# Rebuilding the preparation stage of a fused attention and local-attention kernel, and sending the score maxima to their operand in one transfer

**Profile.** The page is one execution under the profiler, slowest core; times in us unless marked ns, Lnnn a source line. Parts: engine busy times, 40 slices in busy tenths (PEclk is TensorE's granted clock), DMA queues, the critical chain, the costliest instruction groups (busy, mean ns, idle before and its releaser), DMA issues. The chain is left out here.

```text
span 480.6 us, 7779 instructions; the slowest of 8 cores (473.2 to 480.6 us)
## 1 busy us (share of the span) xinstructions
PE 405.2 (84%) x2541; PEld 289.6 (60%) x2541; DVE 335.7 (70%) x797; ACT 219.3 (46%) x463; POOL 251.6 (52%) x223
## 2 busy tenths in 40 slices
PE   1758596969995999999999989998998677887795
PEld 1536274747765767767667767676775334764485
DVE  7585989796869669855858957447002499769974
ACT  2552401341262325454333553353543378877964
POOL 7326000594336817849917959867897645114110
PEclk9997999997997999999999999999999789999999
DMA  7690694000055171046270064090471020001100
GB/s 200 133 204 5 142 208 109 1 0 2 2 120 110 31 159 41 1 99 133 56 162 16 2 131 101 15 206 12 97 232 24 1 57 0 1 2 33 25 0 18
DMA packets 23480, 34.76 MB, mean 72 GB/s; under 512 B 9820, under 2 KB 16486, under 8 KB 21776
## 3 DMA queue, kind: packets, MB, share of 16 engines
q1 hardware_dynamic: 22240, 33.67, 32.3%
q10 hardware_dynamic: 1200, 0.59, 0.5%
HBM read 10.64 MB, written 0.20 MB: 23 GB/s over the span
## 5 line engine op out<-in xcount | busy, mean ns | idle before, releaser
L850 POOL TENSOR_TENSOR psum<-psum,prs 128x712 f32<-128x712 f32 (+2 forms) x96 | 148.4, 1561 | 17.9 <-ACT prs L770 13.8
L770 ACT ACTIVATE prs<-ps 128x712 f32<-128x712 f32 (+2 forms) x128 | 89.1, 697 | 135.7 <-PE ps L624 121.6
L918 DVE TENSOR_REDUCE whole<-ps 128x1 f32<-128x768 f32 (+2 forms) x84 | 80.2, 955 | 34.5 <-PE ps L603 33.3
L847 POOL TENSOR_TENSOR psum<-prs 128x712 f32<-128x712 f32 x16 | 27.7, 1749 | 97.8 <-ACT prs L770 49.6
L622 PE MATMUL ps<-qp,kH 128*128 128x356 f32 (+1 forms) x128 | 46.9, 367 | 7.0 <-issue 2.8
L640 PE MATMUL ps<-prs,cN 128*32 128x356 f32 (+2 forms) x256 | 45.9, 443 | 1.8 <-POOL prs L836 1.7
L640 PE MATMUL ps<-prs,V 128*32 128x356 f32 (+2 forms) x256 | 45.9, 443 | 0.0
L623 PE MATMUL ps<-qp,kp 128*128 128x356 f32 (+1 forms) x128 | 41.1, 321 | 0.0
L624 PE MATMUL ps<-qp,kH 128*128 128x356 f32 (+1 forms) x128 | 41.1, 321 | 0.0
L622 PE MATMUL ps<-qp,kp 128*128 128x356 f32 (+1 forms) x128 | 41.1, 321 | 0.0
L623 PE MATMUL ps<-qp,kL 128*128 128x356 f32 (+1 forms) x128 | 41.1, 321 | 0.0
(11 more groups left out here) (276 smaller groups left out, 942.1 us busy)
## 6 DMA issues: line engine op xcount, KB each, us to landing
kp<-ks SPq DMA_DIRECT2D x48, 256.0 KB, 5.0
qp<-qs SPq DMA_DIRECT2D x32, 192.0 KB, 3.1
qp<-qs SPq DMA_DIRECT2D x32, 96.0 KB, 3.0
wqkv<-in_w_qkv SPq DMA_DIRECT2D x1, 1536.0 KB
f_vO<-f_vN SPq DMA_DIRECT2D x10, 128.0 KB, 2.3
cs<-in_cos_slots SPq DMA_DIRECT2D x4, 256.0 KB, 6.4
wk<-in_w_wink SPq DMA_DIRECT2D x1, 768.0 KB, 9.8
wselk<-in_w_selk SPq DMA_DIRECT2D x1, 768.0 KB, 9.7
```

Of the source, the lines that this page charges most:

```text
L770: act.activation(prs[:, n % NPR, :, lo:], pair(k)[:, :, lo:NQ], ACT.Exp).then_inc(free[k], 1)
L847: pool.tensor_tensor(psum[b][:, e, :, lo:], prs[:, nth(u, 0, e) % NPR, :, lo:], tile[:, :, lo:], ALU.add).then_inc(S(f"summed{e}"), 1)
L850: pool.tensor_tensor(psum[b][:, e, :, lo:], psum[b][:, e, :, lo:], tile[:, :, lo:], ALU.add).then_inc(S(f"summed{e}"), 1)
L918: dve.tensor_reduce(whole[:, n:n + 1], scores[:, 0:2 * w - P], AX.X, ALU.max).then_inc(S("open_keys"), 1)
```

**Timings so far.**

| quantity | before |
|---|---|
| median of 3 runs | 483.21 us (482.76 to 484.09) |
| profiled execution | 482.39 us |
| span of its slowest core | 480.6 us (all cores 473.2 to 480.6) |
| busy TensorE / VectorE / ScalarE / GpSimd | 84% / 70% / 46% / 52% |
| second copy of `yT` on ScalarE (L283) | 11.86 to 12.46 us |
| last of the eight small loads, `wdv`, has landed; first weight transpose (L333) | 14.53 us |
| latent matmuls (L342) begin | 16.22 us |
| last `zk` multiply (L215) | 27.39 to 27.80 us |
| rotation multiplies (L210) on VectorE | first 0.42 us, second 1.48 us, GpSimd's `yTl` subtractions (L254) running beside the second |
| first matmul of the attention (L571) | 36.94 us |

**Reference program.**

```python
# attention layer on x [2, 1024, 128], 16 heads, query and key width 96
nq = rms(x @ w_cq); q = [nq @ w_dq_nope, rope(nq @ w_dq_rope)]
gate = softmax(mean over tokens of x @ w_gate)
ckv = rms(x @ w_ckv); k1 = [ckv @ w_dk_nope, rope(x @ w_krope / 16)]; v1 = ckv @ w_dv
sel = x[sorted top_k(x @ w_imp, 32)]; ks, vs = sel @ w_selk, sel @ w_selv
kw, vw = x @ w_wink, x @ w_winv          # with rope
out = (g0*attn(q,k1,v1, causal) + g1*attn(q,ks,vs) + g2*attn(q,kw,vw, causal)) @ w_proj
# the layer's input is layernorm(x), and x is added to its output; then
# two layers of windowed attention (8 heads of 64, window 64) and gated MLP follow
```

**Patch.** In `prepare`: the weight of the latents (`wlat`) is loaded with a semaphore of its own and its matmuls (unchanged, eight tiles) stand ahead of the weight transposes, no longer behind them. Squares, rotation and scaling read the latents in PSUM (`latents`), and the copies `z` and `zq` are gone. `x` chunks 2 and 3, `yn` and their statistics come late; the diagonal copies (`diagonal`) are the same work in a function. GpSimd's clears of `qp[0]` and `kp[0]` move to the attention block and `cN` moves to VectorE. VectorE copies `V` tiles 5 and 7. Sixteen loads count on a semaphore of the attention, so that the block of `prepare` does not wait for them; the steps that use them do (`qA.1`, `wvo`, `selv`, `selk`, `selw`, and others alike). In the attention, `top_of` has zero columns between the maxima, so that one transfer of 24 rows replaces four of three rows.

```diff
-def prepare(nc, ins, K, late, ps, S):
+def prepare(nc, ins, K, late, ps, S, A):
     NT = 2 * KT
     CH = 4
-    EARLY = 6
+    EARLY = 4
...
-        z = sb("z", [P, KT, LAT])
-        zq = sb("zq", [P, QT, QL])
...
-        small = [(wlat[:], ins["w_lat"]), (cosn[:], ins["cos_keys"]), (cols[:], ins["cols"]), (kx1[QK:, :], ins["key_rows"]),
+        small = [(cosn[:], ins["cos_keys"]), (cols[:], ins["cols"]), (kx1[QK:, :], ins["key_rows"]),
                  (causal[:], ins["causal"]), (wqn[:], ins["w_dq_nope"]), (wdk[:], ins["w_dk_nope"]), (wdv[:], ins["w_dv"])]
-        first = [(wwinv[:], ins["w_winv"]), (wk[:], ins["w_wink"].rearrange("c h d -> c (h d)"))]
+        def query_weights(g):
+            return [(wq[0:QL, g, n, :].rearrange("l (r d) -> l r d", d=HALF), ins["w_q"][:, 4 * g:4 * g + 4, HALF * n:HALF * (n + 1)]) for n in range(3)]
+
         weights = [
-            *[(wq[0:QL, g, n, :].rearrange("l (r d) -> l r d", d=HALF), ins["w_q"][:, 4 * g:4 * g + 4, HALF * n:HALF * (n + 1)]) for g in range(QUADS) for n in range(3)],
-            *[(K["cs"][HALF * r:HALF * (r + 1)], ins["cos_slots"][0:HALF]) for r in range(4)],
+            *[(K["cs"][HALF * r:HALF * (r + 1)], ins["cos_slots"][0:HALF]) for r in range(4)], *query_weights(0),
             (K["res"][:], ins["x_own"].rearrange("(t p) c -> p t c", p=P)),
+        ]
+        later_weights = [
             (late["wproj4"][:], w_proj.rearrange("(g p) c -> p g c", p=P)),
-
+            *query_weights(1), *query_weights(2), *query_weights(3),
             *[(wp[64 * e + VD:64 * e + 2 * VD, :, :], w_proj.rearrange("(p e d) c -> e d p c", e=2, d=VD)[e]) for e in range(2)],
             (late["iota"][:], ins["iota"]), (late["cs2"][:], ins["cos_ranks"]), (late["wselk"][:], ins["w_selk"]), (late["wselv"][:], ins["w_selv"]),
...
+            sp.dma_start(wlat[:], ins["w_lat"]).then_inc(S("wlat_loaded"), 16)
             for dst, src in small:
                 sp.dma_start(dst, src).then_inc(S("small_loaded"), 16)
-            for dst, src in first:
-                sp.dma_start(dst, src).then_inc(S("first_loaded"), 16)
+            sp.dma_start(wwinv[:], ins["w_winv"]).then_inc(S("wwinv_loaded"), 16)
+            sp.dma_start(wk[:], ins["w_wink"].rearrange("c h d -> c (h d)")).then_inc(S("wk_loaded"), 16)
+            for c in range(2, 4):
+                sp.dma_start(x[:, chunk(c), :], x_v[:, chunk(c), :]).then_inc(S(f"x_loaded{c}"), 16)
             for dst, src in weights:
                 sp.dma_start(dst, src).then_inc(S("weights_loaded"), 16)
+            for dst, src in later_weights:
+                sp.dma_start(dst, src).then_inc(A("late_weights"), 16)
             sp.wait_ge(S("weights_loaded"), WEIGHTS)
+
+        def latents(lo, hi, part=slice(2, 6)):
+            return ps[:, part, :].rearrange("p k (e n) -> p (k e) n", e=2)[:, :, lo:hi]
...
+            def values_out(t):
+                dve.wait_ge(S("odd_values"), t // 2 + 1)
+                dve.tensor_copy(V[:, t, :], ps[:, 7, :]).then_inc(S("odd_kept"), 1)
...
-            for g in range(KT // 2):
-                dve.wait_ge(S("lat_full"), g + 1)
-                dve.tensor_copy(z[:, 2 * g:2 * g + 2, :], ps[:, 2 + g, :].rearrange("p (e n) -> p e n", e=2)[:, :, QL:QL + LAT]).then_inc(S("lat_copied"), 1)
-            for j in range(QT):
-                t = KT - QT + j
-                dve.tensor_copy(zq[:, j, :], ps[:, 2 + t // 2, BANK // 2 * (t % 2):BANK // 2 * (t % 2) + QL]).then_inc(S("latq_copied"), 1)
-
-            dve.wait_ge(S("squares"), 1)
...
+            x1, x2 = latents(QL + KVL, QL + KVL + HALF), latents(QL + KVL + HALF, QL + LAT)
+            dve.wait_ge(S("squares"), 2)
...
-            dve.tensor_tensor(zk[:, :, ROPE:], z[:, :, 0:KVL], rrms[:, 0:KT].unsqueeze(2).to_broadcast([P, KT, KVL]), ALU.mult).then_inc(S("zk"), 1)
-            dve.tensor_tensor(zqn[:], zq[:], rrms[:, KT:].unsqueeze(2).to_broadcast([P, QT, QL]), ALU.mult).then_inc(S("zq"), 1)
-
...
+            dve.tensor_tensor(zk[:, :, ROPE:], latents(QL, QL + KVL), rrms[:, 0:KT].unsqueeze(2).to_broadcast([P, KT, KVL]), ALU.mult).then_inc(S("zk"), 1)
+            dve.tensor_tensor(zqn[:], latents(0, QL)[:, KT - QT:, :], rrms[:, KT:].unsqueeze(2).to_broadcast([P, QT, QL]), ALU.mult).then_inc(S("zq"), 1)
+            dve.tensor_tensor(K["cN"][:], latents(QL, QL + KVL), rrms[:, 0:KT].unsqueeze(2).to_broadcast([P, KT, KVL]), ALU.mult).then_inc(S("cN"), 1)
+            diagonal(0, wdk_diag)
+            diagonal(1, late["diag"])
+            for c in range(2, 4):
+                statistics(c)
             for c in range(2):
                 keys = slice(BANK * c, BANK * (c + 1))
                 dve.wait_ge(S("kH1"), c + 1)
                 dve.tensor_tensor(K["kL1"][0:QK, keys], kx1[0:QK, keys], K["kH1"][0:QK, keys].bitcast(F32), ALU.subtract).then_inc(S("kL1"), 1)
-            dve.wait_ge(S("v_full"), KT)
-            dve.tensor_copy(V[:, KT - 1, :], ps[:, 7, :]).then_inc(S("last_values"), 1)
+            values_out(5)
+            for c in range(2, 4):
+                normalise(c)
+            values_out(7)
...
-            for n, tile in enumerate((K["qp"][0], K["kp"][0])):
-                pool.memset(tile[QK:].bitcast(F32), 0.0).then_inc(S("rows_cleared"), 1)
-                pool.wait_ge(S("rows_cleared"), n + 1)
-            pool.memset(K["qp"][0][QK:QK + 2].rearrange("r e a s q -> r (e a) s q")[:, :, 0, :].bitcast(F32), 1.0).then_inc(S("query_rows"), 1)
-            pool.wait_ge(S("query_rows"), 1)
...
-            pool.tensor_tensor(K["cN"][:], z[:, :, 0:KVL], rrms[:, 0:KT].unsqueeze(2).to_broadcast([P, KT, KVL]), ALU.mult).then_inc(S("cN"), 1)
...
-            for c in range(2, 4):
-                act.dma_start(x[:, chunk(c), :], x_v[:, chunk(c), :]).then_inc(S(f"x_loaded{c}"), 16)
...
-            for c in range(2, 4):
-                root_of_variance(c)
+            for c in range(2):
+                keys = slice(BANK * c, BANK * (c + 1))
+                act.wait_ge(S("yT"), c + 1)
+                act.activation(K["yTh"][:, keys], yT[:, keys], ACT.Copy).then_inc(S("yTh"), 1)
+            act.wait_ge(S("lat_full"), KT // 2)
+            act.activation(sqk[:], latents(QL, QL + KVL), ACT.Square).then_inc(S("squares"), 1)
+            act.activation(sqq[:], latents(0, QL)[:, KT - QT:, :], ACT.Square).then_inc(S("squares"), 1)
             act.wait_ge(S("weightsT"), 1)
             act.activation(wqnT[:].rearrange("p g l -> p (g l)"), ps[:, 7, 0:QUADS * QL], ACT.Copy).then_inc(S("wqnT"), 1)
-            act.wait_ge(S("first_loaded"), 16 * len(first))
+            act.wait_ge(S("msq"), 2)
+            inverse_root(msq[:], ln_msq[:], rrms[:], "rrms", 0)
+            values_out(0)
+            values_out(1)
+            act.wait_ge(S("wk_loaded"), 16)
             for n in range(3):
                 act.activation(by_head(K["wkh"], n), part_of(wk, n), ACT.Copy).then_inc(S("wkh"), 1)
...
+            values_out(2)
+            values_out(3)
...
-            for t in range(EARLY, KT - 1):
-                values_out(t)
+            values_out(4)
+            for c in range(2, 4):
+                root_of_variance(c)
+            values_out(6)
...
+            pe.wait_ge(S("wlat_loaded"), 16)
...
                 if t == 0:
-                    pe.wait_ge(S("first_loaded"), 16 * len(first))
+                    pe.wait_ge(S("wwinv_loaded"), 16)
+                if t == 1:
                     pe.wait_ge(S("wqnT"), 1)
                 if t >= 2:
-                    pe.wait_ge(S("v"), t - 1)
-                pe.matmul(ps[:, 7 * (t % 2), :], yT[:, P * t:P * (t + 1)], wwinv[:], start=True, stop=True).then_inc(S("v_full"), 1)
+                    pe.wait_ge(S("odd_kept" if t % 2 else "even_kept"), t // 2)
...
-        whole, last, top_of = (sb(n, [P, 4 * QT]) for n in ("whole", "last", "top_of"))
-        mT = sb("mT", [4 * QT, P], F32R)
+        whole, last = (sb(n, [P, 4, QT]) for n in ("whole", "last"))
+        top_of = sb("top_of", [P, 4, 2, QT])
+        mT = sb("mT", [8 * QT, P], F32R)
...
-            key_rows(0)
-            sp.wait_ge(S("rows_cleared"), 2)
-            key_rows(1)
+            for b in range(2):
+                sp.wait_ge(S("rows_cleared"), b + 1)
+                key_rows(b)
...
-                    for e in range(2):
-                        for a in range(2):
-                            n = QT * (2 * e + a)
-                            if u == 1:
-                                sp.wait_ge(S("rows_set"), 1)
-                            sp.dma_start(qp[b][QK:QK + 1, e, a, HI, :].bitcast(F32).rearrange("x (j p) -> x j p", p=P),
-                                         mT[n:n + QT, :].bitcast(F32)).then_inc(S(f"maxrows{b}"), 16)
+                    if u < 2:
+                        sp.wait_ge(S("rows_set"), u + 1)
+                    rows = qp[b][QK:QK + 1].rearrange("x e a s q -> x (e a s q)").bitcast(F32)
```

(98 more changed lines are left out.)

**Forecast.** Preparation was taken as bounded by VectorE's compute chain and the load queue, with TensorE the chain after the first exponent scores. Savings of 3.5 + 1.2 = 4.7 us took 483.2 to 478.5 us, range 475.5 to 481.6.

**Effect.** Faster: a run takes 3.0% less time than it did.

The kernel took 468.40 us (467.16 to 469.41), against 482.99 us for the kernel before beside it: a ratio of 0.9697 (95% interval 0.9664 to 0.9730), 14.6 us faster. The profile's page is of core 6 now, with a span of 465.4 us; the eight cores lie between 462.8 and 465.4. The rows here are of core 1, which was the page's core before.

What follows compares the result with a forecast made beforehand.

Steps and rivals of the forecast that it cites:

- its sum, 3.5 + 1.2 = 4.7 us: Whole kernel: 3.5 us from an earlier attention start plus 1.2 us from one maxima transfer, giving 483.2 - 4.7 = 478.5 us.
- Step one: Preparation: with its compute and load bounds both attacked, the attention starts near 33.5 us instead of 36.94, 3.5 us sooner.
- the forecast start of 33.5 us: End of preparation: the attention was to start near 33.5 us instead of 36.94.
- near 12.5: Preparation's compute chain: latent matmuls start when yT is copied, near 12.5 us instead of 16.22, about 4 us sooner.
- The forecast tail: End of VectorE's preparation work: with cN, statistics, normalising and value copies there, its last copy at 32 to 33 us.
- idle work that only moves: GpSimd's clears, about 7 us, move to where it is idle; second pair's key rows are sent about 1 us later.
- VectorE's longer tail: End of preparation: VectorE's added work, slowed beside GpSimd (0.42 us multiplies took 1.48), might end no sooner than 36.4 us.
- the way to the other side: VectorE's longer tail, plus late-weight transfers delaying the attention's first placements by 2 us: about 485 us; chance of slower 0.04.
- Step two: Preparation's loads: 2 MB of late weights no longer hold the block; the loads still awaited land near 22 us.
- Step three: Maxima before the first exponent scores: four transfers hold the queue 2.85 us, TensorE idles 2.77; one transfer saves some 1.2.
- later pairs hardly wait on it: Maxima transfer in later pairs of the attention: hardly any waiting on it, so no further saving was counted.
- Step four: From the first exponent scores on, TensorE is the chain, so nearly all of the 4.7 us should reach the end.

**Why the prediction was right on the direction and wrong on the size.**

The prediction was 478.5 us with a range of 475.5 to 481.6; the kernel took 468.4. The step that failed is its sum, 3.5 + 1.2 = 4.7 us: 3.5 for an earlier start of the attention, 1.2 for one transfer instead of four, and nothing for the tile that the change enlarges and for what that moves. The terms it had were right within 2 us each; the missing one is worth 7 to 8 us.

**The main cause.** About half of the gain, 7 to 8 of 14.6 us, comes from a side effect of the change and from none of its intended parts: the tile `top_of` grew, and the tile `prs` behind it moved up by 32 bytes in each partition. With that, the one VectorE scaling of `wp` that runs beside GpSimd's sums over `prs` takes 1.5 us instead of 6.6. An otherwise unchanged kernel before, with a 32-byte gap in front of `prs`, took 474.62 us against 483.56; the kernel after, with `prs` put back by 32 bytes, took 475.85 us instead of 468.40. By the ratios that is 6.6 us (0.9864) and about 8 us (0.9862 against 0.9697), with some us of uncertainty in each. The mean attention stage moved by 8.0 and 7.8 us in the two, 6.0 and 6.5 us in the stretch with the scaling, 3.2 and 1.3 us in the stretch before it, less 1.2 us and nothing elsewhere. In that earlier stretch a second VectorE instruction beside GpSimd's sums, a comparison of two rows, took 3.1 to 3.2 us on seven cores before and 1.3 to 1.5 with the gap. In the stretch with the scaling about 5 us are the scaling itself. In the kernel before (core 1) TensorE stood idle for 5.23 us behind it, its granted clock fell from 1.00 (2.4 GHz) to 0.50 (1.2 GHz) and stayed there through the 4 us of matmuls that followed, while it stayed at 1.00 with the gap. A third wait in front of the scaling, added to before (481.67 us) or taken from after (468.19 us), changed neither the scaling nor the time beyond its noise.

**What two engines do there.** The Trainium skill, "SBUF — State Buffer", section "Who interferes with whom", has VectorE's `tensor_scalar` in its two-port mode share a pair of ports with GpSimd, as a lock held for a whole instruction. By that rule the scaling should wait for one GpSimd sum at most, if the turns went round: the trace agrees with 1.57 us, which ends 0.6 us behind the sum in progress. The 6.60 us go beyond it, since the scaling stayed blocked over three further sums, and there the measurement decides: read as a lock, it was retaken by a stream of GpSimd instructions, three times over. Who gets it at such a boundary depended on a shift of 32 bytes; why was not found.

**Step one, preparation starts the attention 3.5 us earlier: right in kind, short in size.** The mean start over the cores moved from 34.8 to 30.3 us, by 4.5. On core 1, from which the 36.94 us came, it moved by 7.5, but that core was the latest of the eight before (33.0 to 36.9), so the forecast start of 33.5 us was worked out from an outlier. The latent matmuls began at 9.98 us, not near 12.5. The forecast tail was also too long: VectorE's last copy ended at 28.3 us, not 32 to 33. Two things had been left out. GpSimd's clears of `kp` and `qp` were called idle work that only moves, but they held VectorE up. Before and after, timeline of core 1, lines on VectorE and GpSimd:

```profile
4.66 3.51 POOL L243 MEMSET kp<- 32x4096 f32 x1
5.48 2.71 DVE L167 TENSOR_SCALAR var<-mv 128x4 f32<-128x4 f32 x1
```

```profile
6.19 0.17 DVE L176 TENSOR_SCALAR var<-mv 128x4 f32<-128x4 f32 x1
```

Four elements in each partition took 2.71 us beside a clear, until its end at 8.17, and 0.17 us without one; transposing `y` began at 8.01 instead of 9.84. And the rotation's multiplies, 0.42 and 1.48 us before, are all 0.42 us in the page's core after (14.39 to 16.39), as they are through before GpSimd's subtractions (of `wkl` now) begin at 16.73. VectorE's longer tail, which the prediction feared as the way to the other side, cost little: its multiplies that read the latents in PSUM took 0.42 us even beside GpSimd's subtractions (core 1, 17.46 to 18.58 us).

**Step two, late weights no longer hold the block: half right.** Their landing does not, but the queue still issues them before its own wait, which the prediction left out: on core 1 the last issue ends at 28.89 us, VectorE's last copy at 28.27, and the attention starts at 29.39. On all eight cores the queue is the last, by 0.5 to 2.1 us. Nothing delayed the attention's first transfers visibly: with the new preparation alone the first exponent scores came 43.7 us after the start of the attention, and 44.0 before.

**Step three, one transfer saves 1.2 us: right at the place, short in total.** With the place of `prs` equal, one transfer instead of four brought the first exponent scores 1.0 us (new preparation) and 1.4 us (old) closer to the start of the attention, and shortened the whole attention by 2.9 and 2.4 us. That later pairs hardly wait on it missed 1.0 to 1.9 us. They lie in the same places in both preparations: from the `mT` of pair 4 to that of pair 5 it took 34.0 to 34.1 us instead of 34.7, and from pair 6 to pair 7 28.9 to 29.0 instead of 29.9.

**Step four, nearly all of it reaches the end: missed for the preparation.** With the new preparation alone (four transfers, `prs` at its old place) the lead of 4.4 us at the start of the attention shrank to 2.6 at the start of the later layers, and to 3.0 us in the measured time (479.03 us, ratio 0.9938). Two places show it, on all eight cores. First, TensorE waits 1.4 to 1.6 us for the keys of pair 2, against 0.3 to 0.5 before, and the way from the `mT` of pair 2 to that of pair 3 takes 35.2 us instead of 34.0. Core 3, before and with the new preparation alone:

```profile
174.30 0.43 PE L622 MATMUL ps<-qp,kH 128*128 128x356 f32 x1 [0.34 <-DVE ks L890]
```

```profile
168.91 0.43 PE L617 MATMUL ps<-qp,kH 128*128 128x356 f32 x1 [1.44 <-DVE ks L894]
```

Second, ahead of the `mT` of pair 6 TensorE waits 1.7 to 1.8 us for GpSimd in both kernels; before, its clock stays at full speed, with the new preparation it falls, and the way from the `mT` of pair 5 takes 33.4 us instead of 31.9. Windows of core 3 behind that wait (us, PE busy, clock, DMA share, GB/s), before and with the new preparation alone:

```profile
279.00:281.00 2.00, 2.00 (x17) 1.00 0.96 203
281.00:283.00 2.00, 2.00 (x14) 1.00 0.96 196
```

```profile
274.00:276.00 2.00, 2.00 (x8) 0.53 0.96 206
276.00:278.00 2.00, 2.00 (x10) 0.62 1.04 224
```

The two make 2.7 us; 0.9 us come back in small gains elsewhere. The keys are late because the last key transfer before them lands 4.8 to 4.9 us behind the `mT` of pair 2 instead of 3.3 to 3.4, though it is issued at the same distance, 1.7 to 1.8 us ahead of that `mT`. Why was not found, and the new preparation does not always do it: in the kernel after, with the third wait in front of the scaling taken out, the keys held TensorE for 0.3 to 0.6 us only.

The parts add up. In the attention stage: 338.6 us before, + 1.8 (new preparation), - 2.9 (one transfer), - 7.8 (place of `prs`) = 329.7 us, as measured, and 4.5 us at its start. Without the shift of `prs` the forecast of 478.5 would have met 475.85 us, just inside the range, and that partly because two errors offset each other: the preparation gave 2.6 to 3.0 us at the end and not 3.5, the single transfer 2.4 to 2.9 and not 1.2.

**What to carry to other kernels.**

When a change alters the size of any tile, it moves the tiles behind it; before a gain is credited to the change's idea, its pieces are to be run apart, and one of them is the bare shift. In a trace, look for VectorE instructions of one source in SBUF that take several times their usual length beside back-to-back GpSimd work: the price is paid by whoever waits on VectorE, and again in TensorE's clock. Such work may be better placed where GpSimd pauses, and clears on GpSimd where VectorE has nothing to do; no kernel here tried the first. And a queue that still issues loads for later holds the block by that alone, though no one waits for their landing.

**What the hardware showed that was not expected.**

- A 32-byte shift of the tile that GpSimd reads (from byte 207,392 to 207,424 of a partition, from an odd to an even multiple of 32) decided on every core of six profiled variants and of before and after whether VectorE's scaling took 1.5 or 6.6 us. GpSimd's own sums hardly changed (1.56 us mean in both). Only these two places were tried, so a rule of odd and even multiples is not shown.
- A scaling of 128x4 elements on VectorE took 2.71 us beside a GpSimd clear that only writes, against 0.17 us.
- The same wait can cost TensorE's clock or not. Ahead of the `mT` of pair 6 TensorE idles 1.7 to 1.8 us on every core before and with the new preparation alone; the mean clock from the `mT` of pair 5 on is 1.00 on all eight cores before, and 0.95 on all eight with it. In the kernel after, the wait of 2.0 to 2.3 us for the keys of pair 2 comes with a fallen clock on six cores (0.91 between 155 and 175 us); with `prs` 32 bytes down the wait is 2.0 to 2.1 us and the clock stays at 1.00 on all eight.
